# Reordered TensorE stages, split state products and two copies in flight in a six-layer linear-attention kernel

## The chip, the cores and the metric

The kernel runs on one NeuronCore of one Trainium2 chip. The metric is device time in microseconds for one execution. The times are of several executions; the profile is of one more, with a time of its own.

## What is computed

The input `x` is 8 sequences of 1024 tokens with 128 channels, in float32. It is normalised to `xn`. The result is `x` plus a six-layer transformer over `xn` plus an int8-quantised 128x128 linear layer over `xn`. One layer of the transformer, cut to what matters:

```python
Qp, Kp = favor_phi(q, omega[l]), favor_phi(k, omega[l])   # exp(u-n), exp(-u-n); 16 heads of 8 channels
scores = where(causal, einsum('bhcim,bhcjm->bhcij', Qp, Kp), 0)   # inside chunks of 128 tokens
num = scores @ V + Qp @ kv_pre        # kv_pre: sum over the chunks before
den = scores.sum(-1) + Qp @ ks_pre
a = (num / (den + 1e-6)) @ Wo[l] + bo[l]
h1 = layer_norm(out + a) * g1[l] + be1[l]
out = layer_norm(h1 + relu(h1 @ W1[l] + bf1[l]) @ W2[l] + bf2[l]) * g2[l] + be2[l]
```

## The kernel before

The tokens are cut into 16 blocks of 512. One block in one layer is a unit; there are 6 x 16 = 96 units, and all values stay on the chip between layers. The engines are programmed apart, each with its own list of instructions and with waits on semaphores. All lists are made by one loop over steps (`for g in steps`). In step i each engine works on several units at once: `g.p` is unit i+2 (projections of keys and queries), `g.f` unit i+1 (features), `g.a` unit i (attention), `g.b` unit i-1 (output projection, first norm, hidden layer), `g.c` unit i-2 (second half of the feed-forward part and second norm), `g.d` unit i-3 (transpose of the result for the next layer). `g.pre` is the normalisation of a new block in the first 16 steps, and `g.quant(k)` are the stages of the quantised layer, of which one block takes its turn every five steps. The order of stages in a step is written out by hand for each engine.

A step on TensorE is: `scores` (two halves, line 385), `project_out` (442), `feed_down` (two halves, 464), `project` of the keys (329), `transpose_z` (449), `logits` (352), `attend` of the first half (state products at line 417, value products at line 425), `transpose_keys` (367), `transpose_z` (449), `values_in` (359), `project` of the queries (329), two `hidden` (329), `attend` of the second half, `keys_values` (400), two more `hidden`, `transpose_att` (435). Every float32 product is two weight loads and two matmuls in the instruction stream, a transpose is one of each. PSUM is the tile X of four banks (logits and scores), the bank B (attention sums), and three banks G that go round; `ring` lists who takes the next one and `tenant_before` who must have left it.

`logits` reads `pairs`, a rearrangement of the projected keys and queries (`qk`) and of their squares (`sq`). ScalarE writes `qk` and `sq` out of PSUM in `operands` (lines 543 and 545), and SyncE's queue issues eight copies of 128 KB between these on-chip tiles for each unit (line 300). All eight count on one semaphore, `paired`, and each waits until the one before has landed; the first also waits until the logits of the unit before have read `pairs`.

`due` (from `FIRST_DUE`) counts TensorE instructions: some wide products are cut into 2 or 4 pieces, so that each step fills a whole number of blocks of 256 instructions. Thus a block begins at the same places in every step, and `FIRST_DUE` sets where.

## Time and profile before

| | us |
|---|---|
| median of 3 runs (lowest, highest) | 2703.94 (2702.17, 2712.48) |
| the profiled execution | 2713.82 |
| its span, first to last instruction | 2712.0 |
| TensorE matmuls busy | 2305.5 |
| VectorE, ScalarE, GpSimd busy | 1695.2, 1208.6, 922.4 |

The span holds 95 full steps from one `scores` to the next, a head in which the pipeline fills and a tail in which it empties. The busy time of TensorE is that of overlapping matmuls, at the clock that it had. Two things have to be read beside it: what the engine waited for in a step, and which chain of work ended last.

### The profile page before, as it was taken

How to read it: one execution, taken by the hardware profiler on the slowest of the kernel's cores; microseconds unless marked ns; L12 is line 12 of the kernel's file. 1: busy time of each engine (PE TensorE's matmuls, PEld its weight loads, DVE VectorE, ACT ScalarE, POOL GpSimd, SP SyncE). 2: the span in 40 equal slices, each digit the busy share in tenths (PEclk: the TensorE clock that was granted, in tenths of full speed). 3: DMA queues.
4: the chain of work that ended last, by engine and by line, in shares of the span. 5: the costliest groups of instructions: out<-in, count | busy, mean ns of one | idle time of the engine just before them, and what ended most of it. 6: DMA issues, size and time to landing. Idle time of an engine off the chain costs nothing.

```text
span 2712.0 us, 135645 instructions
## 1 busy us (share of the span) xinstructions
PE 2305.5 (85%) x60710; PEld 1763.9 (65%) x60710; DVE 1695.2 (63%) x5549; ACT 1208.6 (45%) x2033; POOL 922.4 (34%) x1025
## 2 busy tenths in 40 slices
PE   3688888888888888988888888888898898888887
PEld 2566666666666666666666666666676666677676
DVE  2466666666666665766666666666566666566655
ACT  2354545444444444444444454444444444444442
POOL 2264644232323232323333333232323232222223
PEclk7799999999999999999999999999999999999999
DMA  2211211121111121111112111111111111121211
GB/s 67 67 56 48 61 50 50 42 65 43 48 44 48 42 63 46 50 42 50 42 50 60 50 42 48 42 50 58 50 42 50 40 52 44 57 65 58 65 59 37
DMA packets 114258, 138.34 MB, mean 51 GB/s; under 512 B 15248, under 2 KB 62992, under 8 KB 113680
## 3 DMA queue, kind: packets, MB, share of 16 engines
q1 hardware_dynamic: 113680, 129.67, 15.4%
q8 instruction: 480, 7.86, 1.3%
q14 instruction: 98, 0.80, 0.1%
HBM read 20.56 MB, written 8.39 MB: 11 GB/s over the span
## 4 chain that ended last, share of the span: by engine, by line
DMA 77%; PE 16%; issue 3%; ACT 2%; DVE 1%; SPq 0%; POOL 0%; POOLq 0%; ACTq 0%
DMA pairs<-sq 41%; DMA pairs<-qk 36%; PE X L352 5%; PE B L425 2%; PE G L329 2%; PE B L417 1%; PE G L367 1%; PE G L464 1%; ACT qm L559 1%; PE X L385 1%; PE G L359 1%; ACT qk L543 1%; PE G L449 0%; DVE cum L674 0%; PE G L442 0%
## 5 line engine op out<-in xcount | busy, mean ns | idle before, releaser
L657 DVE TENSOR_TENSOR pw<-X,cst 128x512 f32<-128x512 f32 x768 | 474.0, 680 | 114.9 <-PE X L385 114.8
L543 ACT ACTIVATE qk<-G,vec 128x512 f32<-128x512 f32 x192 | 132.1, 688 | 727.5 <-PE G L329 694.3
L689 DVE TENSOR_SCALAR rden<-B 128x32 f32<-128x32 f32 x192 | 36.5, 190 | 599.3 <-PE B L425 599.3
L425 PE MATMUL B<-vbd,pw 128*32 128x18 f32 x24576 | 298.1, 194 | 130.5 <-issue 130.5
L352 PE MATMUL X<-pairs,om 32*32 32x512 f32 x3072 | 240.1, 692 | 194.4 <-DMA pairs<-sq 191.1
L569 ACT ACTIVATE relu<-G,vec 128x512 f32<-128x512 f32 x384 | 255.5, 696 | 309.1 <-PE G L329 308.6
L464 PE MATMUL G<-w,relu 128*128 128x128 f32 x3072 | 383.7, 278 | 0.8 <-ACT relu L569 0.8
L329 PE MATMUL G<-h_dim,w 128*128 128x256 f32 (+1 forms) x1358 | 381.7, 422 | 2.9 <-ACT h_dim L596 1.7
L425 PEld LDWEIGHTS B<-vbd,pw 128*32 128x32 f32 x24576 | 282.6, 121 | 140.6 <-issue 139.6
L464 PEld LDWEIGHTS G<-w,relu 128*128 128x128 f32 x3072 | 357.8, 192 | 17.1 <-issue 16.1
L818 POOL TENSOR_TENSOR vep<-mv,cst 128x4 f32<-128x4 f32 x224 | 45.7, 204 | 880.7 <-DVE mv L645 880.5
L329 PEld LDWEIGHTS G<-h_dim,w 128*128 128x128 f32 x1358 | 244.4, 191 | 104.8 <-issue 51.4
L865 POOL TENSOR_TENSOR x_tok<-z,r 128x512 f32<-128x512 f32 x96 | 123.0, 1281 | 538.8 <-DVE z L649 538.8
L559 ACT ACTIVATE qm<-qf,cst 128x512 f32<-128x512 f32 x384 | 258.0, 733 | 0.0
L385 PE MATMUL X<-qm,kf 32*64 32x128 f32 x12288 | 242.8, 279 | 8.0 <-DVE pw L657 4.1
L720 DVE TENSOR_TENSOR vbd<-G,r 64x512 f32<-64x512 f32 x192 | 132.3, 689 | 183.9 <-PE G L359 180.9
L820 POOL TENSOR_TENSOR rstd<-vep,cst 128x4 f32<-128x4 f32 x224 | 228.3, 1019 | 17.5
L846 POOL TENSOR_TENSOR h<-z,r 128x512 f32<-128x512 f32 x96 | 122.3, 1274 | 320.4 <-DVE z L649 320.4
L352 PEld LDWEIGHTS X<-pairs,om 32*32 32x32 f32 x3072 | 36.3, 108 | 299.4 <-DMA pairs<-sq 268.3
L649 DVE TENSOR_SCALAR z<-t,mv,rstd 128x128 f32<-128x128 f32 x768 | 213.9, 344 | 20.1 <-POOL rstd L820 17.2
L385 PEld LDWEIGHTS X<-qm,kf 32*64 32x64 f32 x12288 | 190.8, 131 | 41.5 <-issue 22.4
L417 PEld LDWEIGHTS B<-st,qf 128*32 128x32 f32 x6144 | 119.6, 123 | 138.3 <-issue 132.7
(69 smaller groups left out, 3537.7 us busy)
## 6 DMA issues: line engine op xcount, KB each, us to landing
pairs<-qk SPq DMA_DIRECT2D x384, 128.0 KB, 3.1
pairs<-sq SPq DMA_DIRECT2D x384, 128.0 KB, 3.1
xin<-in_x SPq DMA_DIRECT2D x16, 256.0 KB, 3.3
xe<-in_x SPq DMA_DIRECT2D x16, 256.0 KB, 3.0
result<-res SPq DMA_DIRECT2D x16, 256.0 KB, 2.8
xin<-result SPq DMA_DIRECT2D x16, 256.0 KB, 3.2
result<-x_tok SPq DMA_DIRECT2D x16, 256.0 KB, 3.3
w<-in_W SPq DMA_DIRECT2D x12, 256.0 KB
```

What stands on the lines that cost most here:

```text
L329: last = mm(to[:, k * n:(k + 1) * n], coef, src[:, k * n:(k + 1) * n], start=True, stop=True)
L352: last = mm(X[32 * c:32 * c + 32, row, :], om[rows4, f // NB, :], pairs[rows4, c, :], start=True, stop=True, tile_position=(32 * row, 32 * c))
L385: last = mm(X[HC * h:HC * (h + 1), row, at:at + P].rearrange("p (v t) -> p v t", v=2), kf[rows4[row], g, tok], qm[rows4[row], g, :, tok], ...
L417: mm(B[32 * t:32 * t + 32, at:at + 8 * D1], qf[:, a % 2, g, tok:tok + 32], st[:, 2 * n + cp, g, :], start=(cp == 0 and g == 0), stop=False ...
L425: last = mm(B[32 * t:32 * t + 32, 0:2 * H * D1].rearrange("p (c h k) -> p c h k", c=2, h=H)[:, :, head, :], pw[:, m, row, at:at + 32], vbd ...
L464: last = mm(to[:, n * P:(n + 1) * P], relu[:, k, n * P:(n + 1) * P], weights(c, W_2 + k * P), start=(k == 0), stop=(k == FB - 1))
L543: act.activation(qk[:, j, :], bank_of["kq"[j], f][:, :], ACT.Identity, bias=vec[:, l, V_BK + j:V_BK + j + 1])\
L559: act.activation(qm[:, g, e, :], qf[:, f % 2, g, :], ACT.Copy, scale=cst[:, C_EVEN + e:C_EVEN + e + 1])\
L569: act.activation(relu[:, k, :], bank_of[("h0", "h1", "h2", "h3")[k], b][:, :], ACT.Relu, bias=vec[:, b // NB, V_BF1 + k:V_BF1 + k + 1]).th ...
L649: last = v.tensor_scalar(dst[:, n * P:(n + 1) * P], src[:, n * P:(n + 1) * P], mv[:, i, n, 0:1], rstd[:, i, n:n + 1], ALU.subtract, ALU.mult)
L657: v.tensor_tensor(pw[:, m, row, :].rearrange("p (a t) -> p a t", a=8), X[:, row, :].rearrange("p (a t) -> p a t", a=8), cst[:, C_CAUSAL:C_ ...
L820: g_.tensor_tensor(rstd[:, i, :], vep[:, i, :], pow4, ALU.pow).then_inc(s[signal], 1)
```

## The change

- `FIRST_DUE` goes from 88 to 74 and the tally from 16 to 17 a step: blocks of 256 instructions begin elsewhere.
- On TensorE, `attend` is split into `attend_states` and `attend_values`. The state products of the second half move up between the transposes of `z1` and `values_in`; its value products move behind `keys_values`. The query projection moves up to just behind `transpose_keys`. The ring of banks follows.
- The copies into `pairs` count on two semaphores, `paired0` and `paired1`, by the half of the partitions they read. Each copy waits only for the earlier one of its own half. `logits` waits for one row of `pairs` at a time instead of two.
- ScalarE writes `qk` and `sq` of the queries earlier, on both sides of `h1_dim`, each with its own wait.
- VectorE: `spread_states` moves ahead of the second `mask_scores`, `add_hidden` ahead of the normalisation of `z1`, `divide` of the first half ahead of the second norm's sums, `add_states` ahead of the second `divide`, and the normalisation of `z2` to the end.
- The statistics of a new block run one step earlier (`g.pre` is now unit i+4, `g.x` is unit i+3 for its transpose), and GpSimd does its normalisation at the end of the step.

```diff
@@ -23,7 +23,7 @@
 NH = 2 * CH
 NB = 16
 U = L * NB
-FIRST_DUE = 88
+FIRST_DUE = 74
 D1 = D + 1
 FF = 512
 FB = FF // P
@@ -167,7 +167,8 @@
                     return i + lag if 0 <= i + lag < end else None
 
                 self.i = i
-                self.pre, self.p, self.f, self.a, self.b, self.c = unit(3, NB), unit(2), unit(1), unit(0), unit(-1), unit(-2)
+                self.pre, self.x, self.p = unit(4, NB), unit(3, NB), unit(2)
+                self.f, self.a, self.b, self.c = unit(1), unit(0), unit(-1), unit(-2)
                 self.d = unit(-3, U - NB)
                 self.more = self.c is not None and self.c < U - NB
             def quant(self, k):
@@ -175,14 +176,14 @@
                 e, off = divmod(self.i - 2 - k, 5)
                 return e if off == 0 and 0 <= e < NB else None
 
-        steps = [Step(i) for i in range(-3, U + 2)]
+        steps = [Step(i) for i in range(-4, U + 2)]
 
 
 
         due = FIRST_DUE
-        for g in steps[1:]:
+        for g in steps[2:]:
             if g.i > 0:
-                due += 16 - 9 * (g.pre is not None) - 18 * (g.quant(4) is not None) + 9 * (g.d is None)
+                due += 17 - 9 * (g.x is not None) - 18 * (g.quant(4) is not None) + 9 * (g.d is None)
             products = [u for u in (g.b, g.b, g.b, g.b, g.p, g.p) if u is not None]
             extra = min(max(due // 4, 0), 3 * len(products))
             due -= 4 * extra
@@ -204,8 +205,8 @@
         ring = []
         for g in steps:
             for what, u in (("wo", g.b), ("ff", g.c), ("k", g.p), ("z2", g.d), ("eT", g.quant(4)), ("kt0", g.f), ("kt1", g.f),
-                            ("z1", g.b), ("v", g.f), ("q", g.p), ("h0", g.b), ("h1", g.b), ("kv", g.f), ("h2", g.b), ("h3", g.b),
-                            ("e", g.quant(4)), ("x0", g.pre), ("att", g.a)):
+                            ("q", g.p), ("z1", g.b), ("v", g.f), ("h0", g.b), ("h1", g.b), ("kv", g.f), ("h2", g.b), ("h3", g.b),
+                            ("e", g.quant(4)), ("x0", g.x), ("att", g.a)):
                 if u is not None:
                     bank_of[what, u] = G[len(ring) % 3]
                     tenant_before[what, u] = ring[-3] if len(ring) > 2 else None
@@ -295,10 +296,10 @@
                             for i in range(NG):
                                 row = 32 * (2 * j + i) + 16 * term
 
-                                if j + term + i > 0:
-                                    ck.wait("paired", g.p, 128, 64 * j + 32 * term + 16 * i)
+                                if 2 * j + term > 0:
+                                    ck.wait(f"paired{i}", g.p, 64, 32 * j + 16 * term)
                                 sp.dma_start(pairs[row:row + 16, :, :], src[HC * i:HC * (i + 1), j, :])\
-                                    .then_inc(s["paired"], 16)
+                                    .then_inc(s[f"paired{i}"], 16)
             store_result(U - 1)
             sp.wait_ge(s["e_stored0"], 8 * NB)
             sp.wait_ge(s["e_stored1"], 8 * NB)
@@ -346,8 +347,7 @@
                 ck.wait("pw_ready", f - 1, 8, 8)
                 for row in range(4):
                     rows4 = slice(32 * row, 32 * row + 32)
-                    if row % 2 == 0:
-                        ck.wait("paired", f, 128, 32 * row + 64)
+                    ck.wait(f"paired{row % 2}", f, 64, 32 * (row // 2) + 32)
                     for c in range(4):
                         last = mm(X[32 * c:32 * c + 32, row, :], om[rows4, f // NB, :], pairs[rows4, c, :], start=True, stop=True,
                                   tile_position=(32 * row, 32 * c))
@@ -401,13 +401,12 @@
                                       vbd[:, f % 2, n, head:head + 2, :], start=True, stop=True, tile_position=(0, 32 * t))
                 last.then_inc(s["kv_ready"], 1)
 
-            def attend(a, m):
+            def attend_states(a, m):
                 if m == 0:
                     ck.wait("state_ready", a, 1, 1)
                     ck.wait("att_ready", a - 1, 2, 2)
                 else:
                     ck.wait("att_ready", a, 2, 1)
-                ck.wait("pw_ready", a, 8, 4 * m + 4)
                 for cp in range(2):
                     for g in range(NG):
                         for t in range(4):
@@ -417,6 +416,9 @@
                             mm(B[32 * t:32 * t + 32, at:at + 8 * D1], qf[:, a % 2, g, tok:tok + 32],
                                st[:, 2 * n + cp, g, :], start=(cp == 0 and g == 0), stop=False,
                                tile_position=(0, 32 * t), skip_group_check=True)
+
+            def attend_values(a, m):
+                ck.wait("pw_ready", a, 8, 4 * m + 4)
                 for head in range(H):
                     g, row, e = head // 8, head % 8 // 2, head % 2
                     for t in range(4):
@@ -503,30 +505,33 @@
                 if e is not None:
                     transpose_quantised(e)
                 if g.a is not None:
-                    attend(g.a, 0)
+                    attend_states(g.a, 0)
+                    attend_values(g.a, 0)
                 if g.f is not None:
                     transpose_keys(g.f, 0)
                     transpose_keys(g.f, 1)
+                if g.p is not None:
+                    project(g.p, 1, g.pieces[5])
                 if g.b is not None:
                     transpose_z("z1", g.b, z1, "z1_ready", "z1_transposed")
+                if g.a is not None:
+                    attend_states(g.a, 1)
                 if g.f is not None:
                     values_in(g.f)
-                if g.p is not None:
-                    project(g.p, 1, g.pieces[5])
                 if g.b is not None:
                     hidden(g.b, 0, g.pieces[0])
                     hidden(g.b, 1, g.pieces[1])
-                if g.a is not None:
-                    attend(g.a, 1)
                 if g.f is not None:
                     keys_values(g.f)
+                if g.a is not None:
+                    attend_values(g.a, 1)
                 if g.b is not None:
                     hidden(g.b, 2, g.pieces[2])
                     hidden(g.b, 3, g.pieces[3])
                 if e is not None:
                     multiply_quantised(e)
-                if g.pre is not None:
-                    transpose_z("x0", g.pre, z0, "z0_ready", "z0_transposed")
+                if g.x is not None:
+                    transpose_z("x0", g.x, z0, "z0_ready", "z0_transposed")
                 if g.a is not None:
                     transpose_att(g.a)
 
@@ -536,14 +541,18 @@
             act.wait_ge(s["const_loaded"], 112)
             act.wait_ge(s["bsq_ready"], 1)
 
-            def operands(f, j):
+            def operand(f, j, term):
                 l = f // NB
                 ck.wait("projected", f, 2, j + 1)
-                ck.wait("paired", f - 1, 128, 64 * j + 64)
-                act.activation(qk[:, j, :], bank_of["kq"[j], f][:, :], ACT.Identity, bias=vec[:, l, V_BK + j:V_BK + j + 1])\
-                    .then_inc(s["operands_ready"], 1)
-                act.activation(sq[:, j, :], bank_of["kq"[j], f][:, :], ACT.Square, bias=b_sq[:, l, j:j + 1], scale=SQ_SCALE)\
-                    .then_inc(s["operands_ready"], 1)
+                for i in range(NG):
+                    ck.wait(f"paired{i}", f - 1, 64, 32 * j + 16 * term + 16)
+                from_bank = bank_of["kq"[j], f][:, :]
+                if term == 0:
+                    act.activation(qk[:, j, :], from_bank, ACT.Identity, bias=vec[:, l, V_BK + j:V_BK + j + 1])\
+                        .then_inc(s["operands_ready"], 1)
+                else:
+                    act.activation(sq[:, j, :], from_bank, ACT.Square, bias=b_sq[:, l, j:j + 1], scale=SQ_SCALE)\
+                        .then_inc(s["operands_ready"], 1)
 
             def features(f, i):
 
@@ -589,16 +599,18 @@
                 if g.f is not None:
                     store_keys(g.f, 0)
                     store_keys(g.f, 1)
+                if g.p is not None:
+                    operand(g.p, 1, 0)
                 if g.b is not None:
                     l = g.b // NB
                     ck.wait("z1_transposed", g.b, 1, 1)
                     ck.wait("hidden_ready", g.b - 1, 4, 4)
                     act.activation(h1_dim[:, :], bank_of["z1", g.b][:, :], ACT.Identity, bias=vec[:, l, V_BE1:V_BE1 + 1],
                                    scale=vec[:, l, V_G1:V_G1 + 1]).then_inc(s["h1_dim_ready"], 1)
+                if g.p is not None:
+                    operand(g.p, 1, 1)
                 if g.f is not None:
                     mask_queries(g.f, 0)
-                if g.p is not None:
-                    operands(g.p, 1)
                 if g.b is not None:
                     ck.wait("ff_down", g.b - 1, 1, 1)
                     hide(g.b, 0)
@@ -756,38 +768,40 @@
                     mask_scores(g.a, 0)
                 if g.b is not None:
                     add_rest(g.b)
+                if g.a is not None:
+                    spread_states(g.a)
+                    mask_scores(g.a, 1)
+                if g.b is not None:
                     ck.wait("t1_ready", g.b, 1, 1)
                     norm_stats(t1, 1, lambda: ck.wait("stats1", g.b, 4, 4), "stats1", "mv1")
-                if g.a is not None:
-                    mask_scores(g.a, 1)
-                    spread_states(g.a)
+                if g.c is not None:
+                    add_hidden(g.c)
                 if g.b is not None:
                     ck.wait("rstd1", g.b, 1, 1)
                     ck.wait("z1_transposed", g.b - 1, 1, 1)
                     ck.wait("h1_scaled", g.b - 1, 1, 1)
                     normalise(z1, t1, 1, "z1_ready")
+                if g.a is not None:
+                    divide(g.a, 0)
+                if g.c is not None:
+                    ck.wait("t2_ready", g.c, 1, 1)
+                    norm_stats(t2, 2, lambda: ck.wait("stats2", g.c, 4, 4), "stats2", "mv2")
+                if g.f is not None:
+                    store_values(g.f)
                 if g.pre is not None:
                     dve.wait_ge(s[f"x_loaded{g.pre % 2}"], 16 * (g.pre // 2 + 1))
                     ck.wait("z0_ready", g.pre - 1, 1, 1)
                     norm_stats(xin[:, g.pre % 2, :], 0, lambda: ck.wait("stats0", g.pre, 4, 4), "stats0", "mv0")
-                if g.c is not None:
-                    add_hidden(g.c)
-                    ck.wait("t2_ready", g.c, 1, 1)
-                    norm_stats(t2, 2, lambda: ck.wait("stats2", g.c, 4, 4), "stats2", "mv2")
-                if g.a is not None:
-                    divide(g.a, 0)
                 if g.f is not None:
-                    store_values(g.f)
+                    add_states(g.f)
+                if g.a is not None:
+                    divide(g.a, 1)
                 if g.c is not None:
                     ck.wait("rstd2", g.c, 1, 1)
                     if g.c <= U - NB:
                         ck.wait("z2_transposed", g.c - 1, 1, 1)
                     ck.wait("x_scaled", g.c - 1, 1, 1)
                     normalise(z2, t2, 2, "z2_ready")
-                if g.a is not None:
-                    divide(g.a, 1)
-                if g.f is not None:
-                    add_states(g.f)
                 e = g.quant(0)
                 if e is not None:
                     ck.wait("xe_loaded", e, 16, 16)
```

On TensorE the order of a step in the middle of the program changes as follows, from the logits to the end of the hidden layer (here a float32 product stands once). Before:

```order
L352 MATMUL X<-pairs,om 32x512 x16
L417 MATMUL B<-st,qf 32x72 x16
L425 MATMUL B<-vbd,pw 32x2x9 x64
L367 MATMUL G<-cst,kf 128x128 x8
L449 MATMUL G<-cst,z 128x128 x4
L359 MATMUL G<-w,x_dim 128x128 x4
L329 MATMUL G<-x_dim,w 128x512
L329 MATMUL G<-h_dim,w 128x256 x4
L417 MATMUL B<-st,qf 32x72 x16
L425 MATMUL B<-vbd,pw 32x2x9 x64
L400 MATMUL G<-vbd,ktok 32x36 x32
L329 MATMUL G<-h_dim,w 128x256 x4
```

After:

```order
L352 MATMUL X<-pairs,om 32x512 x16
L416 MATMUL B<-st,qf 32x72 x16
L427 MATMUL B<-vbd,pw 32x2x9 x64
L367 MATMUL G<-cst,kf 128x128 x8
L330 MATMUL G<-x_dim,w 128x512
L451 MATMUL G<-cst,z 128x128 x4
L416 MATMUL B<-st,qf 32x72 x16
L359 MATMUL G<-w,x_dim 128x128 x4
L330 MATMUL G<-h_dim,w 128x256 x4
L400 MATMUL G<-vbd,ktok 32x36 x32
L427 MATMUL B<-vbd,pw 32x2x9 x64
L330 MATMUL G<-h_dim,w 128x256 x4
```

The query projection (`x_dim,w`) and the second group of state products (`st,qf`) moved up, the second group of value products (`vbd,pw`) moved behind `keys_values`.

On SyncE's queue these are the eight copies of one unit with the semaphores that each waits for. Before:

```order
L300 DMA pairs<-qk 16x4x512 [waits operands_ready,logits_ready]
L300 DMA pairs<-qk 16x4x512 [waits paired]
L300 DMA pairs<-sq 16x4x512 [waits paired,operands_ready]
L300 DMA pairs<-sq 16x4x512 [waits paired]
L300 DMA pairs<-qk 16x4x512 [waits paired,operands_ready]
```

After:

```order
L301 DMA pairs<-qk 16x4x512 [waits operands_ready,logits_ready]
L301 DMA pairs<-qk 16x4x512
L301 DMA pairs<-sq 16x4x512 [waits paired0,operands_ready]
L301 DMA pairs<-sq 16x4x512 [waits paired1]
L301 DMA pairs<-qk 16x4x512 [waits paired0,operands_ready]
```

The second copy of a unit no longer waits, and each later one waits for the copy two places ahead of it.

## Rows read from the trace of the kernel before

**Rows 1.** The page's busy times, and the chain that ended last by engine.

```profile
PE 2305.5 (85%) x60710; PEld 1763.9 (65%) x60710; DVE 1695.2 (63%) x5549; ACT 1208.6 (45%) x2033; POOL 922.4 (34%) x1025
...
DMA 77%; PE 16%; issue 3%; ACT 2%; DVE 1%; SPq 0%; POOL 0%; POOLq 0%; ACTq 0%
```

**Rows 2.** The chain in order of time: start us, us, what.

```profile
1314.02 1.20 PE X L352 x16
...
1338.99 3.04 DMA pairs<-sq
1342.07 2.07 PE X L352 x16
```

**Rows 3.** Waits: engine and line, waited for, us in total, times, longest us.

```profile
PE X L352 <- DMA pairs<-sq: 191.1, 90, 10.3
...
PE B L425 <- issue: 130.5, 95, 3.6
```

**Rows 4.** Timeline of TensorE in one step: start us, us, instructions [idle before].

```profile
1314.02 1.09 PE L352 MATMUL X<-pairs,om 32*32 32x512 f32 x16 [1.65 <-DMA pairs<-sq]
1315.05 0.71 PE L417 MATMUL B<-st,qf 128*32 128x72 f32 x32
1315.57 1.43 PE L425 MATMUL B<-vbd,pw 128*32 128x18 f32 x128
1316.93 1.09 PE L367 MATMUL G<-cst,kf 128*128 128x128 f32 x8
...
1318.29 1.14 PE L359 MATMUL G<-w,x_dim 128*128 128x128 f32 x8
1319.27 1.02 PE L329 MATMUL G<-x_dim,w 128*128 128x512 f32 x2
1320.13 1.93 PE L329 MATMUL G<-h_dim,w 128*128 128x256 f32 x8
1321.99 0.71 PE L417 MATMUL B<-st,qf 128*32 128x72 f32 x32
1322.51 0.92 PE L425 MATMUL B<-vbd,pw 128*32 128x18 f32 x87
1325.02 0.54 PE L425 MATMUL B<-vbd,pw 128*32 128x18 f32 x41 [1.58 <-issue]
```

**Rows 5.** Busy us by engine, PEclk, DMA share, GB/s in two stretches.

```profile
1340.40:1347.10 6.70, 5.03 (x136) 3.04 (x140) 0.80 (x8) 1.64 (x3) 2.70 (x4) 0.50 0.11 34
1302.10:1329.04 26.94, 22.95 (x634) 17.76 (x633) 18.54 (x61) 12.53 (x22) 7.50 (x8) 1.00 0.13 42
```

**Rows 6.** Timeline of TensorE one step later.

```profile
1342.07 1.96 PE L352 MATMUL X<-pairs,om 32*32 32x512 f32 x16 [3.52 <-DMA pairs<-sq]
```

**Rows 7.** Timeline of TensorE in the head, and the last step's scores.

```profile
49.84 1.96 PE L352 MATMUL X<-pairs,om 32*32 32x512 f32 x16 [10.34 <-DMA pairs<-sq]
...
63.50 1.86 PE L385 MATMUL X<-qm,kf 32*64 32x128 f32 x64 [2.51 <-DVE pw L657]
...
2670.81 1.21 PE L385 MATMUL X<-qm,kf 32*64 32x128 f32 x64
```

**Rows 8.** DMA queue: the copies' packets between 1304.5 and 1307.6 us.

```profile
q1 hardware_dynamic: 80, 0.13, 12.4%
```

**Rows 9.** The page's queue of instruction fetches, and that queue between 1322.0 and 1323.3 us.

```profile
q8 instruction: 480, 7.86, 1.3%
...
q8 instruction: 1, 0.02, 5.5%
```

**Rows 10.** Timeline of VectorE in the same step.

```profile
1306.39 0.68 DVE L704 TENSOR_TENSOR t<-G,x_tok 128x512 f32<-128x512 f32 x1
...
1308.31 2.45 DVE L657 TENSOR_TENSOR pw<-X,cst 128x512 f32<-128x512 f32 x4
1310.68 1.35 DVE L681 TENSOR_TENSOR st<-cum,cst 128x1152 f32<-128x1152 f32 x1
...
1326.57 1.76 DVE L674 TENSOR_TENSOR cum<-cum,G 128x36 f32<-128x36 f32 x8
1328.25 0.42 DVE L742 TENSOR_SCALAR qe<-qe 128x512 f32<-128x512 f32 x1
```

More of the change, by code:

```diff
@@ L509, in _ @@
                     transpose_keys(g.f, 1)
-                if g.b is not None:
-                    transpose_z("z1", g.b, z1, "z1_ready", "z1_transposed")
-                if g.f is not None:
-                    values_in(g.f)
                 if g.p is not None:
@@ L574, in _ @@
                 if g.p is not None:
-                    operands(g.p, 0)
+                    operand(g.p, 0, 0)
+                    operand(g.p, 0, 1)
                 if g.d is not None:
@@ L610, in _ @@
                     hide(g.b, 3)
-                if g.pre is not None:
-                    ck.wait("z0_transposed", g.pre, 1, 1)
-                    act.activation(x_dim[:, g.pre, :], bank_of["x0", g.pre][:, :], ACT.Copy).then_inc(s["x0_dim"], 1)
+                if g.x is not None:
+                    ck.wait("z0_transposed", g.x, 1, 1)
+                    act.activation(x_dim[:, g.x, :], bank_of["x0", g.x][:, :], ACT.Copy).then_inc(s["x0_dim"], 1)
                 if g.a is not None:
@@ L758, in _ @@
                     add_rest(g.b)
+                if g.a is not None:
+                    spread_states(g.a)
+                    mask_scores(g.a, 1)
+                if g.b is not None:
                     ck.wait("t1_ready", g.b, 1, 1)
                     norm_stats(t1, 1, lambda: ck.wait("stats1", g.b, 4, 4), "stats1", "mv1")
-                if g.a is not None:
-                    mask_scores(g.a, 1)
-                    spread_states(g.a)
+                if g.c is not None:
+                    add_hidden(g.c)
                 if g.b is not None:
@@ L768, in _ @@
                     normalise(z1, t1, 1, "z1_ready")
+                if g.a is not None:
[3 more added lines that the diff above has]
+                    norm_stats(t2, 2, lambda: ck.wait("stats2", g.c, 4, 4), "stats2", "mv2")
+                if g.f is not None:
+                    store_values(g.f)
                 if g.pre is not None:
@@ L786, in _ @@
                     normalise(z2, t2, 2, "z2_ready")
-                if g.a is not None:
-                    divide(g.a, 1)
-                if g.f is not None:
-                    add_states(g.f)
                 e = g.quant(0)
@@ L850, in _ @@
                         .then_inc(s["h1_ready"], 1)
-                if g.pre is not None:
-                    ck.wait("mv0", g.pre, 4, 4)
-                    inv_std(0, "vep0", "rstd0", lambda: ck.wait("vep0", g.pre, 1, 1))
-                    ck.wait("rstd0", g.pre, 1, 1)
-                    ck.wait("z0_transposed", g.pre - 1, 1, 1)
-                    ck.wait("x0_tok", g.pre - 1, 1, 1)
-                    normalise(z0, xin[:, g.pre % 2, :], 0, "z0_ready")
                 if g.c is not None:
@@ L874, in _ @@
                             .then_inc(s["x_stored"], 1)
-                if g.pre is not None:
-                    ck.wait("z0_ready", g.pre, 1, 1)
-                    g_.tensor_tensor(by_chunk(x_tok[:, g.pre, :]), by_chunk(z0[:, :]), bo0[:, :].unsqueeze(1).to_broadcast(chunks),
-                                     ALU.add).then_inc(s["x0_tok"], 1)
                 e = g.quant(1)
@@ L896, in _ @@
                     g_.tensor_tensor(res[:, e % 2, :], res[:, e % 2, :], acc[:, :], ALU.add).then_inc(s["e_summed"], 1)
+                if g.pre is not None:
+                    ck.wait("mv0", g.pre, 4, 4)
+                    inv_std(0, "vep0", "rstd0", lambda: ck.wait("vep0", g.pre, 1, 1))
+                    ck.wait("rstd0", g.pre, 1, 1)
+                    ck.wait("z0_transposed", g.pre - 1, 1, 1)
+                    ck.wait("x0_tok", g.pre - 1, 1, 1)
+                    normalise(z0, xin[:, g.pre % 2, :], 0, "z0_ready")
+                if g.pre is not None:
+                    ck.wait("z0_ready", g.pre, 1, 1)
+                    g_.tensor_tensor(by_chunk(x_tok[:, g.pre, :]), by_chunk(z0[:, :]), bo0[:, :].unsqueeze(1).to_broadcast(chunks),
+                                     ALU.add).then_inc(s["x0_tok"], 1)
 def constants(np):
```

6 lines of the change are left out of this document (4 added, 2 removed).

## The prediction

> **What bounds the kernel now.** I read the page first for the engines and the chain that ended last. TensorE is busy 85% of the span, yet 77% of the chain lies on DMA and 16% on TensorE [rows 1]. The chain in order of time says which DMA: between the end of one unit's logits and the second half of the next unit's stand eight copies into `pairs`, one behind the other, each 3.0 us when nothing disturbs it, and then 1.2 us of logits that let the next eight begin [rows 2]. Eight times 3.04 plus 1.2 plus the gaps is about 25.7 us, and some copies take longer.
>
> The second view is what TensorE waited for. Two waits stand out: 191.1 us for the last copies, ahead of `logits`, and 130.5 us in 95 waits in the value products of line 425, where nothing in the profile released it ("issue") [rows 3]. That is one wait per step, of 1.37 us in the mean. The timeline of one step shows where: 87 of the 128 matmuls of the second half run, then 1.58 us of nothing, then the other 41 [rows 4].
>
> Third, the step itself. The second-half scores of the first and the last unit start at 63.50 and 2670.81 us, 95 steps apart [rows 7], so a step takes 27.45 us. In one whose waits were short the span was 26.94 us, TensorE was busy 22.95 us of it, and the granted clock was full, 2.4 GHz [rows 5]. So 4.5 us of a mean step are not work at full clock. The two waits are (191.1 + 130.5) / 96 = 3.35 us of this. The remaining 1.15 us are small waits and slow clock: after a wait of 3.52 us for a copy the same eight products of the logits take 1.96 us instead of 1.09 [rows 4, 6], and the granted clock of that stretch is 0.50, the level of 1.2 GHz [rows 5].
>
> **The copies, two in flight.** A copy's packets keep the 16 engines busy for 12.4% of the 3.1 us that it takes [rows 8], which is 0.4 us. The rest is time before the first packet and behind the last one, and in it a second copy can move. With two semaphores the chain is four rounds. A round lasts 3.04 us at the least and, if the second copy's packets and issue lie wholly behind the first's, some 0.6 us more (an estimate: 0.4 us of packets and as much again for the issue, partly overlapped). That makes 12.2 to 14.6 us per unit where it was 25. The first two rounds start when the logits end, the other two when ScalarE has written the queries. Their projection now stands behind the key transposes, some 4 us behind the logits by the timeline [rows 4], so they start some 6 us behind them and end 12.1 to 13.3 us behind them. The next logits come a step later, less their own 1.1 us: at 21.9 us or more. So the copies leave the path, with 8 us of cover. I cost them at nothing. If the cover were gone, each microsecond beyond it would be one per step. With them goes the wait of 2.0 us a step, and with the long waits goes the slow clock that followed them, except in the head.
>
> **The wait inside the value products.** Products and their weight loads come to 2 x 60,710 instructions [rows 1]; the fetch queue moved 480 packets of 16 KB [rows 9]. With the waits in the program that is 256 instructions per packet. Counting in rows 4 (a matmul and its load are two instructions), 128 matmuls ahead of the stall is the start of the `x_dim,w` and `h_dim,w` products of line 329, and 128 more ahead is the 22nd matmul of the first-half value products. So the stall is at the start of a block, and the fetch queue has one packet moving at 1322.0 to 1323.3 us [rows 9], just ahead of the stall's end at 1325.02. The block that starts in line 425 at about 1315.8 lasts to 1319.8, 4.0 us, and its successor is there in time. The one that starts in line 329 lasts 3.5 us and its successor comes 1.6 us late, 5.1 us behind its start. The difference is what stands at a block's head: small products that pass in a tenth of a microsecond, or products of 256 and 512 columns that take some 2 us for the first sixteen instructions. I read this as: the next fetch starts only when the head of the block has been passed.
>
> In the built program the five blocks of a full step now begin in the two `scores`, in the first-half value products, about a quarter into them, in the second-half state products, near their middle, and in the second-half value products. None begins in lines 329 or 359. From the durations of rows 4 the shortest of the new blocks is the one from the first-half value products to the state products (about 1.1 + 1.1 + 1.0 + 0.5 us of value products, key transposes, query projection, `z1` transposes): 3.7 us. Next is 4.0 us; the other three are 4.3 to 5.0. A block of 4.0 us that starts in small products had no wait. So the new price lies between 0 and the old 1.37 us; the row it is nearest to is the 4.0 us block, and I take 0.2 us a step.
>
> The Trainium skill (Runtime: NRT & Kernel Launch, section Instruction fetch mechanics) speaks against this part: it gives TensorE room for 2048 instructions and calls a block's crossing mostly hidden. By that the stall would not be a fetch, and moving block starts would bring nothing; the sum would be that of the first rival below. This trace agrees only with its block size of 256.
>
> **VectorE's new order.** Its work is 17.7 to 18.5 us of the step [rows 1, 5], so it does not bind by its sum, but it is waited for in turn. Behind the first scores come a mask of 2.45 us, 0.68 us for the residual, now the 1.35 us of `spread_states`, then the second mask of 2.45 us [rows 10], and the logits need the tile X that this mask frees. These four are 6.9 us. TensorE's work from the end of the first scores to the logits is output projection, the two feed-forward halves, second scores, key projection and a transpose: about 1.0 + 1.9 + 1.2 + 1.9 + 0.9 + 0.5 = 7.4 us. Thus 0.4 us of slack. The stages of the quantised layer stand at the end of VectorE's step, ahead of the mask; they take from 0.85 us (two of 0.42 [rows 10]) to about 2, and VectorE has some 0.8 us free there (an estimate: 22.95 less 18.5 us of work, over its five or six waits in the step). So lateness is 0 to 1.2 us, nearer the lower end because four of five steps carry only one such stage: I take 0.3 us. `add_states`, 1.76 us [rows 10], now runs ahead of the second `divide`, for which the last transpose of the step waits. TensorE covers it with two `hidden` of 1.9 us: 0 to 0.5 us, I take 0.1.
>
> The rest of the moves cost nothing: ScalarE is busy 45% [rows 1], and the new block's statistics lie in VectorE's wait for `keys_values`, in the first 16 steps only. Padding by `due` keeps the count of instructions.
>
> **The sum.** A step is 22.95 + 0.2 + 0.3 + 0.1 = 23.55 us, and 95 of them 2237. The head was 63.5 us; in it a unit's first chain of eight copies is waited for in full (10.34 us of wait [rows 7]), and saves about 10.8 by the rounds above; the first steps, which fill the pipeline, stay longer than the others, for which I add 15. The tail, 2712.0 - 2670.8 = 41.2, stays. Together 52.7 + 15 + 2237 + 41.2 = 2346 us of span and 2348 with the 1.8 us around it. The profiled execution lay 0.36% above the median, so I forecast 2340 us.
>
> **Rivals.**
> First: the stall in line 425 is not moved by where blocks begin, or the new blocks stall as the old one did. For it: its releaser is not shown. Against: the 4.0 us block. It gives 95 x 1.17 = 111 us more, 2450.
> Second: VectorE takes over. The slack of 0.4 us is thin, and a late mask delays the scores, which delay the next mask. With 1.5 us more per step it is 2480. Against: 18.5 us of work in 22.95 [rows 5] leaves it 4.4 us of waiting to give up.
> Third: two copies of one queue do not overlap, and the change does not do what it says. Then the chain stays at 25.7 us and more, a step is about 26.5, and the time 2610. Against: the packets fill only an eighth of a copy.
> Fourth, on the other side: the doubled copy traffic delays the fetches. To lose everything, a step must gain 27.45 - 23.55 = 3.9 us; every block's successor would have to come 0.8 us later than the block lasts, and some 1.5 us later than now. At 5 us a step the time is 2810. Against: the DMA engines are busy 13% of a step [rows 5].
>
> **How the numbers follow.** Forecast 0.67 (its own range 2285 to 2410, with the step from 23.0 to 24.3), first rival 0.10, second 0.15, third 0.06, fourth 0.02. The range reaches from the forecast's lower end to the second rival, 2280 to 2480, and leaves out the last two and the tails. About 0.5% is what a measurement here tells from no change. Faster by more than that: 0.96; within it 0.02; slower 0.02.
>
> **What would show it.** In the new profile the chain should lie on TensorE with little DMA; the wait ahead of `logits` should fall below 20 us in all; "issue" in the value products below 30 us; the granted clock should be near full behind the head; TensorE's busy share should exceed 93%. Wrong would be: a wait of about a microsecond per step at some new block start, `logits` or `scores` waiting for the masks of `pw`, or copies that still land 3 us apart.

## The result

The changed kernel takes 2587.22 us (median of 4 runs, 2585.12 to 2594.55) where the kernel before takes 2705.66 (4 runs): a ratio of 0.9564, with a 95% interval of 0.9537 to 0.9591. The direction was forecast; 2340 us and the range of 2280 to 2480 were not met. The profiled execution has a span of 2583.3 us. One of the four executions of query_twice below, 2526.77 us, was in a slower state of the chip and is left out of its time.

The page of the changed kernel, busy times and the chain that ended last; they answer to [rows 1]:

```profile
PE 2229.5 (86%) x60744; PEld 1773.6 (69%) x60744; DVE 1722.6 (67%) x5549; ACT 1219.0 (47%) x2033; POOL 947.0 (37%) x1025
...
PE 74%; issue 12%; DVE 10%; POOL 3%; DMA 1%; ACT 0%; SPq 0%; POOLq 0%; DVEq 0%; ACTq 0%
```

DMA has left the chain, from 77% to 1%. But TensorE is busy 86%, not the 93% that were to be seen, and 12% of the chain is "issue": time in which an engine waited for nothing that the profile shows.

What TensorE waited for in the changed kernel (us in total, times, longest); they answer to [rows 3]:

```profile
PE B L427 <- issue: 228.6, 89, 5.9
...
PE B L416 <- issue: 33.4, 55, 1.1
...
PE X L385 <- DVE pw L669: 20.0, 16, 2.2
...
PE X L352 <- DMA pairs<-sq: 7.2, 2, 4.0
```

The wait for the copies fell from 191.1 to 7.2 us. The wait inside the second-half value products did not fall to below 30 us: it grew from 130.5 to 228.6 us, and a new one of 33.4 us appeared in the state products.

The timeline of TensorE in a step of the changed kernel, and of the same place two steps later; it answers to [rows 4]:

```profile
1307.60 0.72 PE L416 MATMUL B<-st,qf 128*32 128x72 f32 x32
1308.13 1.39 PE L427 MATMUL B<-vbd,pw 128*32 128x18 f32 x128
1309.45 1.09 PE L367 MATMUL G<-cst,kf 128*128 128x128 f32 x8
1310.38 1.02 PE L330 MATMUL G<-x_dim,w 128*128 128x512 f32 x2
1311.24 0.60 PE L451 MATMUL G<-cst,z 128*128 128x128 f32 x4
1311.77 1.00 PE L416 MATMUL B<-st,qf 128*32 128x72 f32 x32
...
1316.09 0.43 PE L427 MATMUL B<-vbd,pw 128*32 128x18 f32 x29
1319.31 1.01 PE L427 MATMUL B<-vbd,pw 128*32 128x18 f32 x98 [2.79 <-issue]
...
1365.43 1.28 PE L427 MATMUL B<-vbd,pw 128*32 128x18 f32 x127
```

After 30 of 128 matmuls of line 427 TensorE stands for 2.79 us; in the last row it runs all of them without a wait. The second-half scores of unit 0 start at 55.37 us and those of unit 95 at 2537.76, so a step takes 26.13 us where 23.55 was forecast. The two "issue" waits are (228.6 + 33.4) / 95 = 2.76 us of it, and the forecast had 0.2 for them. Without them a step is 23.4 us.

The queue of instruction fetches in three stretches of this trace, 1309.2 to 1316.4, 1316.4 to 1317.7 and 1358.6 to 1363.8 us (packets, MB, share of 16 engines):

```profile
q8 instruction: 1, 0.02, 1.3%
...
q8 instruction: 1, 0.02, 5.8%
...
q8 instruction: 2, 0.03, 2.3%
```

In the first stretch one packet moves, behind the block that began in the first-half value products (about 1308.4). The block that began in the state products, at 1312.3, has its successor fetched only from 1316.4 on, 4.1 us behind its start, when TensorE is already at that block's end. In the third stretch, two steps later, both fetches move within 5.2 us, and there is no wait. So a fetch that starts late is what TensorE waits for; the question is why it starts late.

For the experiments I read, in each trace, where blocks of 256 instructions begin (from the instructions of the built program, counted), when TensorE starts a block's first instruction, and when the fetch queue's packets start and end. I call the block that begins in the first-half value products V and the next one, which begins in the state products, S. In the changed kernel, over 82 steps behind the first dozen, two cases stand apart. In 78 steps TensorE reaches S a median of 1.42 us after the end of V's fetch (that is, the one that brings S; I call this time the margin); the next fetch then starts 4.17 us behind the start of S, and the value products wait 2.56 us. In the other 4 steps the margin is 1.76 us, the next fetch starts after 0.99 us, and nothing waits. All times of this kind below are medians. This gave the theory: S is reached too soon after it landed, because V lasts only 3.7 us; then the fetch that follows is late. A margin of 1.42 us is in fact none: products that stand for a fetch run again 1.43 us after its last byte, and in most of these steps TensorE already stands at S (0.65 us in the middle).

### The profile page after: what moved, and what is told of

Same layout as the page of the kernel before. It is cut to its first block, busy times and chain, and to the rows that moved or that the text cites. A ratio compares the mean times of both kernels' runs of the same rounds, so it can differ in the third digit from the quotient of the medians.

```text
span 2583.3 us, 135806 instructions
## 1 busy us (share of the span) xinstructions
PE 2229.5 (86%) x60744; PEld 1773.6 (69%) x60744; DVE 1722.6 (67%) x5549; ACT 1219.0 (47%) x2033; POOL 947.0 (37%) x1025
## 4 chain that ended last, share of the span: by engine, by line
PE 74%; issue 12%; DVE 10%; POOL 3%; DMA 1%; ACT 0%; SPq 0%; POOLq 0%; DVEq 0%; ACTq 0%
PE G L330 21%; PE G L466 10%; PE B L427 10%; PE X L385 7%; PE B L416 5%; DVE pw L669 5%; PE G L359 4%; PE G L367 4%; PE X L352 3%; PE G L451 3%; PE G L444 3%; PE G L400 3%; PE G L437 2%; DVE z L661 1%; DVE stats L653 1%
## 5 line engine op out<-in xcount | busy, mean ns | idle before, releaser
L578 ACT ACTIVATE relu<-G,vec 128x512 f32<-128x512 f32 x384 | 263.9, 688 | 500.6 <-PE G L330 487.0
L427 PE MATMUL B<-vbd,pw 128*32 128x18 f32 x24576 | 296.1, 190 | 228.8 <-issue 228.6
L330 PE MATMUL G<-h_dim,w 128*128 128x256 f32 (+1 forms) x1378 | 446.9, 473 | 0.9 <-ACT h_dim L608 0.9
L427 PEld LDWEIGHTS B<-vbd,pw 128*32 128x32 f32 x24576 | 271.8, 113 | 239.9 <-issue 238.0
L330 PEld LDWEIGHTS G<-h_dim,w 128*128 128x128 f32 x1378 | 284.8, 220 | 71.5 <-issue 28.9
L686 DVE TENSOR_TENSOR cum<-cum,G 128x36 f32<-128x36 f32 x720 | 138.3, 192 | 114.6 <-PE G L400 91.7
L330 PE MATMUL G<-x_dim,w 128*128 128x512 f32 (+2 forms) x486 | 202.1, 519 | 3.1 <-ACT x_dim L625 3.1
L416 PEld LDWEIGHTS B<-st,qf 128*32 128x32 f32 x6144 | 109.3, 109 | 131.8 <-issue 129.1
L416 PE MATMUL B<-st,qf 128*32 128x72 f32 x6144 | 154.4, 230 | 35.1 <-issue 33.4
```

Source lines behind the costliest of these rows:

```text
L330: last = mm(to[:, k * n:(k + 1) * n], coef, src[:, k * n:(k + 1) * n], start=True, stop=True)
L416: mm(B[32 * t:32 * t + 32, at:at + 8 * D1], qf[:, a % 2, g, tok:tok + 32], st[:, 2 * n + cp, g, :], start=(cp == 0 and g == 0), stop=False ...
L427: last = mm(B[32 * t:32 * t + 32, 0:2 * H * D1].rearrange("p (c h k) -> p c h k", c=2, h=H)[:, :, head, :], pw[:, m, row, at:at + 32], vbd ...
L578: act.activation(relu[:, k, :], bank_of[("h0", "h1", "h2", "h3")[k], b][:, :], ACT.Relu, bias=vec[:, b // NB, V_BF1 + k:V_BF1 + k + 1]).th ...
L686: v.tensor_tensor(dst.rearrange("p (k e) -> p k e", e=D1), cum[:, a % 2, c, :].rearrange("p (k e) -> p k e", e=D1), term, ALU.add).then_in ...
```

## The experiments

Each ratio is to the kernel before, run on the same chip (2690.8 to 2710.5 us there). Differences between two changed kernels are of their medians; where the chips differ they are uncertain by some 15 us. The edits are shown by their main lines; `...` stands for lines left out.

**values_first.** V is made longer in time without more work, by an exchange of two stages:

```diff
+                if g.f is not None:
+                    values_in(g.f)
                 if g.a is not None:
                     attend_states(g.a, 1)
-                if g.f is not None:
-                    values_in(g.f)
```

> The changed kernel with values_in moved ahead of the second-half state products, so that the block of 256 instructions that begins in the first-half value products lasts some 1.1 us longer in time (about 4.8 us instead of 3.7) and the next one 1.1 us less; no work is added or removed. Theory (the block from the value products to the state products is shorter in time than a fetch takes, so TensorE's sequencer arrives at its end before the next block is there, and the fetch after that starts late): the wait of 2.5 us per step in the second-half value products falls to 0 to 0.6 us, and the time to 2330 to 2430 us. Rival one (the fetch is held back by the program's wait for v_stored ahead of keys_values, wherever that block began): VectorE stores the values 1 us earlier, so about 1 us per step of the 2.5 goes, 2490 us. Rival two (the two copies in flight hold back the fetch): no change, 2587 us.

Measured: 2328.59 us, 0.8656 (0.8632 to 0.8681). The rows of its waits:

```profile
PE B L427 <- issue: 80.7, 51, 4.4
...
PE B L416 <- issue: 2.3, 8, 0.3
```

An exchange of two stages of unchanged work takes 259 us off the changed kernel, to the lower end of what was expected. V lasts 4.4 us now. In 42 of 83 steps S is reached 1.38 us after its landing and the value products still wait (1.5 us); in 41 it is 2.30 us, and they don't. The time is by the theory; the stages moved also bring the wait for `v_stored` forward, so the cause needs the next runs.

**query_twice.** V is made longer by work that is useless:

```diff
+                for _ in range(times - 1):
+                    wide(to, weights(f, (W_K, W_Q)[j]), x_dim[:, f % NB, :], 1)
...
-                    project(g.p, 1, g.pieces[5])
+                    project(g.p, 1, g.pieces[5], 2)
```

> The changed kernel with the query projection computed twice into the same bank (one product of 512 columns more per step, 0.9 us of TensorE's work, same result), four padding instructions fewer per step and FIRST_DUE 58, so that the blocks begin at the same places as in the changed kernel. Theory (block too short in time): the work falls into the short block and makes it 4.6 us; the wait of 2.5 us in the second-half value products and the 0.5 us at the second-half state products go, and the step falls from 26.2 to 24.1 us, 2390 us, although work was added. Rival one (held back by the wait for v_stored): v_stored comes 0.9 us later too, the wait stays, 26.2 + 0.9 us a step, 2670 us. Rival two (copies hold back the fetch): 2670 us.

Measured: 2496.08 us, 0.9284 (0.9249 to 0.9319). Adding 0.9 us of work to each step makes the changed kernel 91 us faster by the medians, 76 by the ratios, which excludes both rivals, as they were put. But it is 106 us more than the theory gave, and the rows tell why:

```profile
PE B L430 <- issue: 121.0, 47, 3.4
...
PE B L419 <- issue: 1.5, 7, 0.3
```

Half the waits are left, in 42 of 83 steps, split as above: S reached 1.48 us after its landing with a wait, 2.21 us without. V's fetch itself differs between the two: it starts 1.52 us behind V's start in the bad steps and 0.85 in the good ones, and takes 1.58 us instead of 1.34. Something delays it in half the steps; the copies into `pairs`, which start at the same time, are the suspect, and late_copies tests it.

**copies_only.** The semaphores alone, in the kernel before:

```diff
-                                if j + term + i > 0:
-                                    ck.wait("paired", g.p, 128, 64 * j + 32 * term + 16 * i)
+                                if 2 * j + term > 0:
+                                    ck.wait(f"paired{i}", g.p, 64, 32 * j + 16 * term)
...
-                                    .then_inc(s["paired"], 16)
+                                    .then_inc(s[f"paired{i}"], 16)
```

> The kernel before with the two semaphores of the copies alone (two copies in flight, logits waiting for one row at a time); TensorE's, ScalarE's and VectorE's orders and FIRST_DUE stay as before. Theory: the wait for copies ahead of the logits goes (191 us of 2712) and with it the slow clock behind it; the wait of 1.4 us per step in line 425 stays or grows as the step gets shorter, so the step is 24.5 to 25.5 us and the time 2430 to 2530 us: as fast as the changed kernel or faster, which then lost by its new order what it gained by the copies. Rival (the new order is what gave the gain, the copies alone move the wait to other places): 2620 us or more.

Measured: 2456.5 us, 0.9139 (0.9122 to 0.9156). The copies alone give 234 us against the kernel before on the same chip (2690.8), twice the 118 us of the whole change: beside two copies in flight the rest of the change, order and starts of blocks, costs time. Its waits:

```profile
PE B L424 <- issue: 194.2, 95, 5.8
...
PE X L351 <- DMA pairs<-sq: 7.3, 2, 3.9
```

**one_copy.** The changed kernel with all copies on one semaphore again, each waiting for the one before:

```diff
-                                if 2 * j + term > 0:
-                                    ck.wait(f"paired{i}", g.p, 64, 32 * j + 16 * term)
+                                if j + term + i > 0:
+                                    ck.wait("paired", g.p, 128, 64 * j + 32 * term + 16 * i)
```

> The changed kernel with one semaphore for the copies again, each copy waiting for the one before; everything else as changed. Theory: the chain of eight copies of 3.05 us and the logits bind again, step 26.3 to 27.5 us, 2600 to 2720 us; the wait in the second-half value products shrinks only where the wait for copies lengthens the step elsewhere. Rival two (the doubled copy traffic holds back the fetches): with single copies the fetch behind the block start in the state products starts within 1.5 us, and the wait in the value products is below 60 us in all.

Measured: 2686.96 us, 0.9996 (0.9969 to 1.0023): without the second copy in flight the new order gives nothing. The chain of copies binds again:

```profile
PE X L352 <- DMA pairs<-sq: 149.9, 59, 10.3
...
PE B L427 <- issue: 128.0, 52, 3.2
```

The wait in the value products is there with single copies too, so the second rival, that doubled traffic alone makes the fetches late, falls. It is there in fewer steps, 40 of 82. That leaves the traffic a part, though the steps are also longer here.

**late_copies.** The changed kernel with the first copy of a unit, and so all of them, starting some 3 us later, clear of V's fetch:

```diff
-                    ck.wait("logits_ready", g.p - 1, 4, 4)
+                    ck.wait("k_transposed", g.p - 1, 2, 2)
```

> The changed kernel, in which the first copy of a unit waits for the key transposes of the unit before instead of its logits, so that the copies start some 3 us later and the fetch behind the block start in the first-half value products meets no packets of the copies. Nothing else is changed. Theory (the block in question is too short for its fetch, and part of what makes the fetch long is that it starts 1.5 us instead of 0.8 us behind the block's start, and takes 1.4 us instead of 1.15, where the copies' packets are in its way): the fetch lands in time in most steps, the 2.5 us waits in the second-half value products fall from 90 to fewer than 30, 2350 to 2450 us. Rival (the length of the block alone decides): no change, 2587 us.

Measured: 2478.35 us, 0.9146 (0.9106 to 0.9187): 109 us less than the changed kernel, by a copy that starts later. V's fetch starts at 0.9 us in nearly all steps and takes 1.0 to 1.2 us, as meant, so the collision is real. It is not enough:

```profile
PE B L427 <- issue: 190.6, 87, 4.1
```

48 of 82 steps still have the long wait. V lasts 3.5 us here, and S is reached 1.35 us after its landing in the bad steps and 1.65 in the others. The theory named the cause and overrated the remedy.

**query_twice_late.** Both remedies with the changed kernel's order of stages: query_twice with the copies starting later.

> The changed kernel with the query projection computed twice (0.9 us of added work per step, blocks begin where they do in the changed kernel) and with the copies starting behind the key transposes; the order of stages is the changed kernel's, values_in stands behind the state products and the wait for v_stored where it was. Theory (a block that lasts long enough for its fetch to have landed well before its end, and a fetch clear of the copies, end the waits, whatever the order of stages): fewer than 15 waits of over half a microsecond in the second-half value products, step about 23.3 us, 2330 to 2390 us, so 200 us faster than the changed kernel with more work. Rival (moving values_in, with the wait for v_stored, was what cured the kernel with values_in first): 40 or more waits stay, 2450 to 2500 us.

Measured: 2315.61 us, 0.8565 (0.8538 to 0.8593), below the 2330 to 2390 expected and the best witness of the study: 272 us less than the changed kernel with 0.9 us more work in each step and no stage moved.

```profile
PE B L430 <- issue: 12.0, 4, 4.6
```

One step of 83 has the wait, and in that one S is reached 1.26 us after its landing. In the others it is 2.30 us, and the next fetch starts 0.58 us behind S. The rival, that moving the wait for `v_stored` was the cure, falls: TensorE's list passes that wait 3.1 us behind the start of S here, as in the changed kernel.

**values_first_late.** values_first with the later copies:

> Both edits: values_in ahead of the second-half state products, and the copies starting behind the key transposes. Theory: nearly no fetch is late, fewer than 15 waits in the value products, 2260 to 2310 us; what is left is TensorE's own work. Rival (collisions do not matter): 2329 us.

Measured: 2259.92 us, 0.8349 (0.8322 to 0.8376), the fastest kernel here, 12.7% below the changed one. Its page, and its wait:

```profile
PE 2109.1 (94%) x60744; PEld 1696.5 (75%) x60744; DVE 1712.1 (76%) x5549; ACT 1213.7 (54%) x2033; POOL 951.2 (42%) x1025
...
PEclk8899999999999999999999999999999999999999
```

```profile
PE B L427 <- issue: 31.9, 84, 2.4
...
PE X L385 <- DVE pw L669: 24.0, 18, 1.8
```

The 84 waits are 0.4 us each, and TensorE is busy 94%.

**blocks_later.** Only the starts of blocks move, by FIRST_DUE 34 in the changed kernel:

```diff
-FIRST_DUE = 74
+FIRST_DUE = 34
```

> The changed kernel with FIRST_DUE 34 instead of 74: all blocks begin 40 instructions later in the program, the order of stages stays. Theory: the block that begins in the first-half value products begins later in them and ends at the end of the state products or in values_in; it gets some 0.3 us longer, so a part of the waits goes: 30 to 70 of them are left, 2420 to 2530 us. Rival (the block starts don't matter): 2587 us.

Measured: 2598.05 us (two executions), 0.9594 (0.9552 to 0.9636), no gain: the theory in its simple form missed. The waits:

```profile
PE B L427 <- issue: 250.5, 96, 3.3
```

V lasts 4.4 us here, but the block behind it now begins at the end of the state products or in `values_in`. In one step it is reached 1.9 us after its landing and its successor is fetched 3.9 us late all the same. So the margin that is needed is not one number: it changes with where the block begins.

**values_first_later.** values_first with FIRST_DUE 42:

> The kernel with values_in ahead of the second-half state products, and FIRST_DUE 42 instead of 74, so that all blocks begin 32 instructions later in the program: the block from the value products to the state products gets some 0.15 us longer, and a block begins in the second feed-forward half. Theory (that block's length against its fetch decides step by step): fewer than the 51 waits in the value products, 2300 to 2330 us, unless the block that begins in the feed-forward products is late in its turn. Rival (only the order of stages matters): 2329 us.

Measured: 2372.92 us, 0.8762 (0.8729 to 0.8796), 44 us slower than values_first by the medians, 29 by the ratios, where a small gain was expected.

```profile
PE B L427 <- issue: 120.6, 91, 3.6
```

V lasts 4.5 us, as meant, but nearly every step waits now, 1.4 us, with margins of 1.63 us. It misses in the same way as the run before: S begins later in the state products.

**copies_only_late.** copies_only with the later copies:

> The kernel before with two copies in flight (all orders as before), and the copies starting behind the key transposes. A block begins in the wide products of the query projection or the hidden layer here, as before the change. Theory in its first form (the fetch's landing against the block's end decides alone): the collision goes, half or more of the 2.0 us per step of waits in the value products go, 2360 to 2410 us. Theory with the block start counted too (where a block begins in wide products its successor is fetched late anyway): 2430 to 2470 us, as the kernel with the copies alone, 2457 us.

Measured: 2361.41 us, 0.8723 (0.8688 to 0.8758): the first form's number.

```profile
PE B L424 <- issue: 123.6, 96, 1.8
```

A third of the waits went with the collision, 194.2 to 123.6 us. Every step still waits 1.3 us. Its block still begins in wide products, which the second form had as the reason; no run shows that this is it. The old order of stages with two copies in flight, started late, is 226 us faster than the changed kernel.

## Why the prediction was wrong

**The copies: right, with an error in size that cost nothing.** TensorE's wait for them is 7.2 us in all, and copies_only and one_copy show that they are the whole gain. I had put their last landing 12.1 to 13.3 us behind the logits. In the changed trace the four rounds are issued at 1307.93, 1312.25, 1315.65 and 1319.85 us, the logits ending at 1307.6, so a round takes 3.4 to 4.3 us, not 3.04 to 3.65. The third round waits for the first two, to 8 us behind the logits, and not for the queries, which I had put at 6; the last copy lands at 1324.6, 17.0 us behind them. The next logits start at 1331.30, so the cover was enough.

**The wait inside the value products: this step failed.** The prediction read: "the next fetch starts only when the head of the block has been passed", so a block that begins in small products has its successor in time, and "I take 0.2 us a step". It was 2.76 us. The other terms together seem right: the span less the two waits is 2583.3 - 262.0 = 2321 us, and the forecast span less its own 0.2 us is 2346 - 19 = 2327. In part that is luck. query_twice_late has 0.9 us more work in each step and 12.0 us of these waits in a span of 2312.1 us (its copies start later); without either, an estimate from these numbers, it would be 2312.1 - 12.0 - 95 x 0.9 = 2215 us. So the terms were some 110 us too high for a kernel without the waits, and about as much came with the waits beyond their own length, the low clock among it (under Clock). Three things were wrong in the step. First, small products at a block's head do not make the next fetch prompt. Whether it is prompt goes with how long before the start of the block that block itself had landed: in the middle 0.4 to 1 us with a margin of 1.7 to 2.3 us, and 4.2 us behind the start with a margin of 1.3 to 1.5 (in the changed kernel, query_twice and its late version; single steps overlap between 1.6 and 2.0). Second, the 4.0 us block of [rows 4], on which the 0.2 rested, was taken for a proof that 3.7 us would do. By the later reading its wait was only passed on, to the block behind it; no run was made for that. Third, I had costed doubled copies as free and as a rival that slows all fetches by 1.5 us. What they do is in between and in one place: they start with V's fetch, and late_copies shows 109 us for it.

The first rival, "the new blocks stall as the old one did", had 0.10; it is what happened, at twice the old price: 2.76 us a step where the old stall took 1.37.

**Whether the waits are fetches.** They are 228.6 us of a span of 2583.3, and query_twice_late takes them down to 12.0 us by more time in V and copies that start later. The Trainium skill (Runtime: NRT & Kernel Launch, section Instruction fetch mechanics) calls the crossing of a block mostly hidden. By that, the waits would not be fetches; the trace disagrees.

**VectorE: right.** Costed at 0.3 + 0.1 us a step, 38 us; TensorE's waits for the masks before the scores are 20.0 us.

**Clock: as followed from the waits.** The wait for copies is gone, but with the new waits of 2.5 us the granted clock of the changed kernel is 0.954 in the mean (0.937 before), and with nearly none of them, in query_twice_late, 0.985. In values_first_late the slices behind the head are all at 9 tenths or more.

**Open.** Why a fetch starts so late when its predecessor arrived with little margin isn't settled. In the changed trace the late ones start 1.04 us (0.95 to 1.47) after TensorE's own list has passed its wait for `v_stored` ahead of `keys_values`. In values_first that wait is passed 1.4 us behind the start of S instead of 3.1, and the late fetches start 1.05 us behind it again. So with the same small margin the fetch is 2.5 us late there instead of 4.2 and the wait 1.5 us instead of 2.56: how late a late fetch is follows that wait, whether it is late does not. It looks as if TensorE's list, which runs ahead of its products, had come to the block's end before the block was there, and took up the next fetch only behind a later wait. No run here shows that, and blocks_later shows that the margin needed moves with the block's start. The old kernel doesn't fit it wholly: there the fetch starts 1.14 us behind the wait for `pw_ready` in nearly every step, though the margin is over 2 us in 37 of 83. That wait stands right behind the wide products in which the block begins in most steps, so the prediction's reading of the old stall, the head of the block, is neither shown nor excluded for that order of stages. The version with the wait for `v_stored` taken away was not tried: the values have to be stored before they are used.

## What to carry to other kernels

When one wait hides another, the second is worth what it will be once the first is gone, not what the trace of before shows: read it again after the first edit alone, before adding edits against it. A long unrolled list on TensorE has to be looked at in blocks of instructions as well as in stages: a block whose products pass quicker than the next block can be fetched (3.7 us here) stops the engine at a place that no semaphore explains, and spreading long products evenly over the blocks, or moving DMA traffic away from the fetch, was worth more here than where in a stage a block begins. Test such a suspicion by adding work: if useless work in the short block makes the kernel faster and the fetch behind it prompt, that speaks for the fetch.

## What the runs showed of the hardware that was not expected

A 16 KB instruction fetch took 0.9 to 1.6 us in nine of ten cases of the changed kernel; the products that it brought ran again 1.2 to 1.8 us after its last byte, 1.43 us in the middle, in nine of ten of the 95 stalls of the kernel before. With two copies of 128 KB in flight a round took 3.4 to 4.3 us in the step shown, where one copy alone takes 3.04 [rows 2]; the second costs 0.4 to 1.3 us, not another 3. Useless work of 0.9 us per step, some 86 us in all, made a kernel about 80 to 90 us faster, and with the copies started 3 us later 272 us.
